# Attention maxima subtracted in PSUM by matmuls of 128 rows, eight banks for layer 0's spreads, and more zero matmuls ahead of each layer's first exponential

## The chip, the cores and the metric

The kernel runs on the eight cores of one Trainium2 chip, one batch element on each, with no traffic between cores. The metric is the device time of the slowest core in microseconds. TensorE is called PE, VectorE DVE, ScalarE ACT, GpSimd POOL and SyncE SP, as in the profile.

## What is computed

A token block x of 256 x 128 goes through two gated layers. The reference, cut to what matters:

```python
x = x + tanh(g_xattn[0]) * attn0(layernorm(x), ctx)   # 16 heads of 8, three image chunks and causal text
x = x + tanh(g_ffn[0])   * fp6_linear(layernorm(x))   # both operands rounded to FP6 in blocks of 32
x = x + tanh(g_xattn[1]) * attn1(layernorm(x), ctx)   # 16 heads of 8, a bias and a mask per key
x = x + tanh(g_ffn[1])   * moe(layernorm(x))          # 8 experts 128 -> 512 -> 128, top 2, layer norm

def attn(q, k, v):                                    # per head
    scores = q @ k.T * 8 ** -0.5 + mask
    return softmax(scores) @ v
```

The softmax subtracts the maximum of each query's row before it takes the exponential.

## The kernel before, in words

Each engine has one program, written out by hand, and semaphores tie them together; nothing is reordered by a scheduler. The 16 heads of an attention are packed as 4 groups t of 4 heads i. Head i of a group has partitions 32i to 32i+31 of the tile `stacks_sb` (`qs`, `ks`): 8 rows of query or key in high and low parts, and further rows for the mask, the bias and, before the change, the maximum. A score matmul thus uses 32 rows of the array, and heads of different i use different rows.

The steps of an attention are these. `stack_spread` (L304 to L309) spreads projected queries and keys into PSUM, and ACT (`stack_column`, L624, L625) or DVE (L784, L787) copies them to `stacks_sb`. `query_scores` (L345, and L350 for the causal part) makes scores with queries on partitions, in the four banks `QS`, used as a ring; DVE takes their maxima (`maxima`: L796 and L797 in layer 0, L799 in layer 1) into `mxp`. When the four heads of a group are done, `max_rows` turns the maxima into a row by two matmuls against the negative identity (L358), and DVE adds that row into the queries (L805). Only then does `key_scores` (L372, L377) make the same scores with keys on partitions, in three banks `KS`, from which the maximum is already subtracted. ACT takes the exponential (L634), and `weigh` (L392) multiplies by the values into `W`. At the end `turn_weighted` transposes (L401), DVE divides by the sums (L832, L835) and `project` (L440, L444) gives the layer's output.

Layer 0 has 320 columns of scores a head (text queries see everything, image chunks only themselves), layer 1 512. Between the layers lies the FP6 linear (a chain of some 12 small DVE operations for each half), and behind layer 1 the experts (L464 to L489), with weights split in high and low parts: the high ones are copied by ACT (L611), the low ones subtracted by POOL (L1051).

`keep_warm(n, dst)` (L287) issues n matmuls of 128 rows and 256 columns on zeros. The table `WARM` gives their number at each place. It stands in places where PE waits for others. Before an attention's loop begins, layer 0 has four spreads done and layer 1 all eight.

## Time and profile before

| | us |
|---|---|
| median of 3 runs (lowest, highest) | 120.5 (119.71, 121.69) |
| the profiled execution: time | 120.22 |
| its span on the slowest core, 7 | 118.3 |
| spans of the eight cores | 113.5 to 118.3 |
| busy on core 7: PE, DVE, ACT, POOL | 98.7, 72.7, 54.8, 46.4 |

The profile is of one execution and shows its slowest core unless another is named. "Granted clock" is the share of 2.4 GHz that TensorE was given: 1.00 is 2.4 GHz, 0.50 is 1.2 GHz. The windows by stage are cut at the first query scores of each layer (14.79 and 56.75), the end of each layer's last exponential (34.77 and 76.26) and the ends of the norms' statistics (40.89, 49.09, 82.79).

### The profile page before, as it was taken

The numbers are of one execution on the slowest core, as the hardware profiler recorded it, in microseconds if no ns is written. First come the engines' busy times: TensorE is split into PE (matmuls) and PEld (weight loads), VectorE is DVE, ScalarE is ACT, GpSimd is POOL, SyncE is SP. The second block draws the span as 40 slices with busy tenths as digits, with TensorE's granted clock in tenths as the row PEclk, the third lists the DMA queues.
The fourth block names the chain that finished last, engine by engine and source line by source line (L and its number), as shares of the span: only waits on it lengthen the run. The fifth ranks groups of instructions, "written<-read, shape, count | busy, mean of one in ns | idle before, by whom it ended". The sixth has DMA issues, their size and how long they took to land.

```text
span 118.3 us, 2186 instructions; the slowest of 8 cores (113.5 to 118.3 us)
## 1 busy us (share of the span) xinstructions
PE 98.7 (83%) x768; PEld 80.8 (68%) x768; DVE 72.7 (61%) x225; ACT 54.8 (46%) x126; POOL 46.4 (39%) x68
## 2 busy tenths in 40 slices
PE   6948899999599892986499975997799999999750
PEld 6937798877475681862388544547599999999630
DVE  6714378465383796511685675214399949999862
ACT  0523262644851288331409197611279866667000
POOL 7519587855210052289950707000400013233330
PEclk9996785555557999555555599689999999999999
DMA  4896899992000000000000000000000000000001
GB/s 96 153 315 126 159 315 318 356 315 100 11 0 22 0 6 0 6 0 0 0 0 0 0 0 0 6 0 0 0 8 0 0 0 0 0 6 0 0 0 44
DMA packets 3388, 6.99 MB, mean 59 GB/s; under 512 B 785, under 2 KB 2066, under 8 KB 3250
## 3 DMA queue, kind: packets, MB, share of 16 engines
q1 hardware_dynamic: 3202, 6.67, 19.8%
q10 hardware_dynamic: 176, 0.18, 0.5%
q8 instruction: 6, 0.10, 0.3%
q14 instruction: 4, 0.03, 0.1%
HBM read 6.72 MB, written 0.13 MB: 58 GB/s over the span
## 4 chain that ended last, share of the span: by engine, by line
PE 59%; issue 14%; ACT 8%; DMA 6%; DVE 6%; POOL 3%; SPq 1%; POOLq 1%; DVEq 0%; ACTq 0%
PE QS L345 9%; DMA wqo<-in_qo 6%; PE W L392 6%; PE KS L372 3%; PE QS L464 3%; PE QS L470 3%; PE QS L467 3%; PE KS L487 3%; PE KS L287 3%; PE KS L298 3%; ACT w2h L611 2%; PE QS L358 2%; PE W L287 2%; PE KS L489 2%; PE KS L488 2%
## 5 line engine op out<-in xcount | busy, mean ns | idle before, releaser
L634 ACT ACTIVATE P<-KS 128x320 f32<-128x320 f32 (+1 forms) x30 | 13.7, 521 | 16.2 <-PE KS L372 8.2
L345 PE MATMUL QS<-stacks_sb 32*128 32x256 f32 (+1 forms) x64 | 15.0, 444 | 1.8 <-DVE mxp L799 1.0
L345 PEld LDWEIGHTS QS<-stacks_sb 32*128 32x128 f32 x64 | 10.9, 280 | 5.1 <-ACT stacks_sb L625 1.2
L956 DVE TENSOR_TENSOR stacks_sb<-P,stacks_sb 128x512 fp32r<-128x512 f32 x16 | 13.2, 823 | 0.6
L670 ACT ACTIVATE P<-QS,late 128x256 f32<-128x256 f32 x32 | 12.7, 496 | 0.0
L1051 POOL TENSOR_TENSOR w2l<-w2raw,w2h 128x1024 fp32r<-128x1024 f32 x4 | 9.4, 2358 | 7.9 <-ACT w2h L611 7.9
L372 PE MATMUL KS<-stacks_sb 32*128 32x256 f32 (+2 forms) x60 | 9.7, 418 | 3.1 <-DVE mxp L799 1.3
L287 PE MATMUL QS<-zeros 128*128 128x256 f32 x53 | 10.6, 363 | 1.2 <-DVE zeros L969 1.2
L392 PE MATMUL W<-P,vst 128*32 128x256 f32 (+2 forms) x128 | 11.4, 516 | 0.2 <-ACT P L634 0.2
L799 DVE TENSOR_REDUCE mxp<-QS 128x2 fp32r<-128x512 f32 x16 | 10.1, 684 | 2.0 <-PE QS L345 2.0
L1051 POOL TENSOR_TENSOR w1l<-w1raw,w1h 128x1024 fp32r<-128x1024 f32 x4 | 9.4, 2356 | 3.1 <-ACT w1h L611 3.1
L487 PE MATMUL KS<-stacks_sb,w2h 128*128 128x256 f32 x32 | 9.7, 304 | 0.7 <-DVE stacks_sb L956 0.7
L287 PEld LDWEIGHTS QS<-zeros 128*128 128x128 f32 x53 | 9.5, 265 | 1.2 <-DVE zeros L969 1.2
L372 PEld LDWEIGHTS KS<-stacks_sb 32*128 32x128 f32 x60 | 6.9, 274 | 4.2 <-DVE mxp L799 1.7
L464 PE MATMUL QS<-x3h,w1h 128*128 128x256 f32 x32 | 9.1, 283 | 0.0
L470 PE MATMUL QS<-x3l,w1h 128*128 128x256 f32 x32 | 9.0, 282 | 0.0
L467 PE MATMUL QS<-x3h,w1l 128*128 128x256 f32 x32 | 9.0, 280 | 0.0
L489 PE MATMUL KS<-stacks_sb,w2h 128*128 128x256 f32 x32 | 8.9, 279 | 0.0
L488 PE MATMUL KS<-stacks_sb,w2l 128*128 128x256 f32 x32 | 8.9, 279 | 0.0
L1150 POOL TENSOR_TENSOR w1raw<-w1raw 128x256 f32<-128x256 f32 x6 | 4.9, 812 | 9.9 <-DVE w1raw L965 9.8
L805 DVE TENSOR_TENSOR stacks_sb<-QS,stacks_sb 128x256 fp32r<-128x256 f32 x8 | 3.4, 424 | 8.5 <-PE QS L358 8.5
L287 PE MATMUL KS<-zeros 128*128 128x256 f32 x42 | 8.1, 342 | 0.0
(231 smaller groups left out, 235.3 us busy)
## 6 DMA issues: line engine op xcount, KB each, us to landing
w1raw<-in_w SPq DMA_DIRECT2D x4, 512.0 KB, 10.5
w2raw<-in_w SPq DMA_DIRECT2D x1, 2048.0 KB, 15.4
late<-in_late SPq DMA_DIRECT2D x1, 408.0 KB, 10.6
wkv<-in_kv SPq DMA_DIRECT2D x1, 320.0 KB, 10.9
wqo<-in_qo SPq DMA_DIRECT2D x1, 320.0 KB, 10.8
wqo<-in_qo SPq DMA_DIRECT2D x1, 256.0 KB, 6.8
wkv<-in_kv SPq DMA_DIRECT2D x1, 256.0 KB, 7.1
cin<-in_ctx ACTq DMA_DIRECT2D x1, 128.0 KB, 2.8
```

Source lines behind the costliest of these rows:

```text
L287: pe.matmul(dst, zeros[:, 0:128], zeros[:], start=start, stop=True, skip_group_check=True)
L345: last = pe.matmul(dst[:, at:at + nk], qs[l][r, t, qt * 128:qt * 128 + 128], ks[l][r, t, 0:nk], start=qt == 0, stop=True, skip_group_check ...
L372: last = pe.matmul(dst[:, b:e], ks[l][r, t, kt * 128:kt * 128 + 128], qs[l][r, t, a:z], start=kt == 0, stop=True, skip_group_check=True)
L392: last = pe.matmul(WV[t // 2][32 * i:32 * i + 32, a:z], vst[l][:, kt, NT * i + t], P[:, t % 2, i, b:e], start=(kt == 0 and t % 2 == 0), st ...
L464: pe.matmul(dst, w1h[:, w], x3h[:], start=True, stop=False)
L467: pe.matmul(dst, w1l[:, w], x3h[:], start=False, stop=False)
L470: pe.matmul(dst, w1h[:, w], x3l[:], start=False, stop=True).then_inc(s["h_ps"], 1)
L487: pe.matmul(dst, w2h[:, w], hh[:, e % 2, f], start=f == 0, stop=False)
L634: act.activation(P[:, t % 2, i, 0:cols], key_bank(n)[:, 0:cols], ACT.Exp, scale=SCALE).then_inc(s["exp_sb"], 1)
L670: act.activation(hr[:, e % 2, f], QS[:, 2 * (e % 2) + f // 2, (f % 2) * S:(f % 2) * S + S], ACT.Relu, bias=c("b1")[:, k:k + 1]).then_inc(s ...
L956: dve.tensor_tensor(hl[:, e % 2, f], hr[:, e % 2, f], hh[:, e % 2, f].bitcast(F32), ALU.subtract).then_inc(s["hl_sb"], 1)
L1051: pool.tensor_tensor(dst[:, h * n:h * n + n], src[:, h * n:h * n + n], hi[:, h * n:h * n + n].bitcast(F32), ALU.subtract).then_inc(s[signa ...
```

## The change

The maximum is no longer put into the queries. For every head two matmuls are added to the key scores in PSUM (`less_max`): the stationary operand is the column of that head's 128 row maxima, repeated 128 times, the moving one a negative identity, so each adds minus the maximum to every key's row. `mxp`, the row matmuls and DVE's addition go.

```diff
+            def less_max(l, n):
+
+                pe.wait_ge(s["max_sb"], counts(l, n))
+                dst = key_bank(n)
+                for qt in range(2):
+                    w = row_max[:, l, qt, n:n + 1].to_broadcast([128, 128])
+                    if l == 1:
+                        to = dst.rearrange("p (k q) -> p k q", k=2)[:, :, qt * 128:qt * 128 + 128]
+                        of = minus_eyes[:].rearrange("p (k q) -> p k q", k=2)[:, :, 0:128]
+                    elif qt == 0:
+                        to, of = dst[:, 0:128], minus_eyes[:, 0:128]
+                    else:
+                        to, of = dst[:, 128:320], minus_eyes[:, 128:320]
+                    last = pe.matmul(to, w, of, start=False, stop=True, skip_group_check=True)
```

The loop over heads now goes by pairs:

```diff
+            def attention(l):
+
+                for n in range(3):
+                    query_scores(l, n)
+                key_scores(l, 0)
+                keep_warm(WARM["first"][l], key_bank(0)[:, 0:S], start=False)
+                less_max(l, 0)
+                for p in range(H // 2):
+                    for n in (2 * p + 3, 2 * p + 4):
+                        if n < H:
+                            query_scores(l, n)
+                    for n in (2 * p + 1, 2 * p + 2):
+                        if n < H:
+                            key_scores(l, n)
+                    less_max(l, 2 * p + 1)
+                    if p >= 2:
+                        weigh(l, p // 2 - 1, p % 2)
+                    else:
+                        keep_warm(WARM["pair"][l], key_bank(2 * p + 2)[:, 0:S], start=False)
+                    if p < H // 2 - 1:
+                        less_max(l, 2 * p + 2)
```

`query_scores` of head n waits for the maximum of head n-3 (three banks), `key_scores` for the exponential of head n-4 (four banks). The halves of a group's weighing are spread over two pairs, and the exponential of head 15 comes in two halves.

Layer 0's eight spreads are all made before its loop, in eight different banks, keys first:

```diff
+            for kind in "kq":
+                pe.wait_ge(s[f"{kind}0_lo"], 1)
+                for t in range(NT):
+                    if (kind, t) == ("q", 3):
+                        pe.wait_ge(s["v0_sb"], 2)
                     stack_spread(kind, 0, t)
...
+            pe.wait_ge(s["rounded"], 3)
+            column_ready("k", 0, 0)
+            keep_warm(WARM["spread"][0], KS[:, 2, 0:S])
+            attention(0)
```

The numbers of zero matmuls, and the waits between which they stand:

```diff
+WARM = {'load': 24, 'x': 4, 'split': 7, 'spread': (4, 4), 'first': (6, 8), 'pair': (4, 4), 'weighed': 2, 'on': (3, 3),
+        'project': 4, 'x1': 4, 'step': 2, 'k1': 2, 'x2': 4, 'veps': 5, 'rstd': 3, 'xnT': 2, 'q1': 9, 'x3': 3, 'last': 2}
+CHAIN_WEIGHT, CHAIN_STEPS = 10, 10
```

In the FP6 chain four zeros follow the projection, four the residual, and two each of ten steps of DVE; then 2, 4, 5 and 3 ahead of the transposes, 2 after them, 9 ahead of the low half, 4 behind the spreads, and 8 behind the first key scores. Up to the first exponential of layer 0 there are 45 zeros for 31, and from there up to that of layer 1, leaving out those at the end of the attention loop, 65 for 32.

Further: the constants are loaded by ACT's queue and the key weights come ahead of the query weights on SP's; `wsel` is loaded early, into columns of `P` that layer 0 does not use. ACT no longer copies high parts between the heads: the first of w1 is copied by POOL, the others by ACT behind the attentions and in the FP6 chain. POOL makes its low parts accordingly:

```diff
             scaled_powers(0, "wdq_sb")
+            n = E * FB * 128 // 4
+            pool.wait_ge(s["w1_in0"], 16)
+            pool.tensor_copy(w1h[:, 0:n], w1raw[:, 0:n]).then_inc(s["first_w1h_sb"], 1)
+            low_part(w1l, w1raw, w1h, 0, "first_w1h_sb", 1, "w1l_sb")
...
+            for h in (1, 2, 3):
+                low_part(w1l, w1raw, w1h, h, "w1h_sb", h, "w1l_sb")
```

PE, layer 0, before: from the zeros ahead of the second row of maxima to the first key scores behind it.

```order
L287 MATMUL W<-zeros 128x256 x3
L358 MATMUL QS<-neg_eye,mxp 128x128 x2
L392 MATMUL W<-P,vst 32x192 x4
L392 MATMUL W<-P,vst 32x128 x4
L345 MATMUL QS<-stacks_sb 128x128
L345 MATMUL QS<-stacks_sb 128x256
L350 MATMUL QS<-causal,eye 128x64 x2
L372 MATMUL KS<-stacks_sb 128x192
L372 MATMUL KS<-stacks_sb 128x128
L377 MATMUL KS<-eye,causal 128x64 x2
```

Three more heads' key scores and three heads' query scores follow before the next row of maxima. PE, layer 0, now: the end of one pair in the middle of the loop (key scores of heads 5 and 6; L377 are the two matmuls of `less_max`).

```order
L356 MATMUL KS<-stacks_sb 128x192
L356 MATMUL KS<-stacks_sb 128x128
L361 MATMUL KS<-eye,causal 128x64 x2
L356 MATMUL KS<-stacks_sb 128x192
L356 MATMUL KS<-stacks_sb 128x128
L361 MATMUL KS<-eye,causal 128x64 x2
L377 MATMUL KS<-minus_eyes,row_max 128x128
L377 MATMUL KS<-minus_eyes,row_max 128x192
L394 MATMUL W<-P,vst 32x192 x4
L377 MATMUL KS<-minus_eyes,row_max 128x128
L377 MATMUL KS<-minus_eyes,row_max 128x192
```

Ahead of these stand the query scores of heads 7 and 8. So a pair has two heads' query scores, for heads that come later, two heads' key scores, and then the subtraction for one head, half a weighing, and the subtraction for the next; the row of maxima that stopped four heads at once is gone.

PE between the layers, before: from the spreads of layer 1's keys to its first query scores.

```order
L309 MATMUL KS<-w2l,spread_to 128x256 x2
L287 MATMUL KS<-zeros 128x256 x12
L449 MATMUL W<-cst,xn_lny 128x128 x2
L298 MATMUL KS<-xnT,natural_q 128x256
L309 MATMUL KS<-w2l,spread_to 128x256 x4
L309 MATMUL W<-w2l,spread_to 128x256 x2
L309 MATMUL KS<-w2l,spread_to 128x256 x2
L345 MATMUL QS<-stacks_sb 128x256 x14
```

The same place now, up to the zeros ahead of the first subtraction.

```order
L279 MATMUL KS<-zeros 128x256 x14
L446 MATMUL W<-cst,xn_lny 128x128 x2
L279 MATMUL KS<-zeros 128x256 x2
L290 MATMUL KS<-xnT,natural_q 128x256
L279 MATMUL QS<-zeros 128x256 x9
L301 MATMUL KS<-w2l,spread_to 128x256 x4
L301 MATMUL W<-w2l,spread_to 128x256 x2
L301 MATMUL KS<-w2l,spread_to 128x256 x2
L279 MATMUL QS<-zeros 128x256 x4
L336 MATMUL QS<-stacks_sb 128x256 x6
L356 MATMUL KS<-stacks_sb 128x256 x2
L279 MATMUL KS<-zeros 128x256 x8
```

The row of 12 zeros became one of 14 in four parts between waits, and 2, 9, 4 and 8 zeros stand where there were none.

## Rows read from the trace of the kernel before

**Rows 1.** All cores: span and mean granted clock.

```profile
core 0: 113.5 us, clock 0.823
...
core 7: 118.3 us, clock 0.798
```

**Rows 2.** Core 7 by stage: busy PE, PEld, DVE, ACT, POOL; then clock, DMA share, GB/s.

```profile
14.79:34.77 19.98, 18.76 (x200) 15.32 (x204) 12.65 (x47) 11.04 (x26) 11.73 (x14) 0.55 0.63 210
...
49.09:56.75 7.66, 5.44 (x28) 4.00 (x24) 1.74 (x5) 2.87 (x8) 6.69 (x5) 0.50 0.00 0
56.75:76.26 19.51, 16.55 (x124) 11.38 (x128) 12.17 (x23) 11.28 (x22) 8.69 (x4) 0.67 0.00 1
...
82.79:118.30 35.51, 29.71 (x229) 27.35 (x227) 27.35 (x73) 18.57 (x48) 7.74 (x10) 1.00 0.02 5
```

**Rows 3.** The same columns, core 0.

```profile
12.00:15.00 3.00, 2.96 (x41) 2.68 (x41) 2.32 (x9) 1.91 (x6) 0.18 (x1) 1.00 0.56 212
16.00:35.00 19.00, 17.78 (x185) 13.85 (x184) 10.69 (x42) 9.51 (x21) 12.15 (x16) 0.50 0.67 209
...
63.20:69.50 6.30, 4.34 (x47) 3.00 (x45) 3.79 (x7) 5.32 (x11) 2.36 (x1) 1.00 0.00 0
```

**Rows 4.** Timeline of core 7, ahead of layer 0: start, us, instructions, idle before.

```profile
13.02 0.45 PE L304 MATMUL W<-rows 4*128 4x256 f32 x1
...
14.79 0.53 PE L345 MATMUL QS<-stacks_sb 32*128 32x128 f32 x8 [0.36 <-ACT stacks_sb L625]
```

**Rows 5.** Timeline of core 7, layer 0, low clock.

```profile
22.33 0.52 PE L358 MATMUL QS<-neg_eye,mxp 128*128 128x128 f32 x2
...
22.78 1.30 PE L392 MATMUL W<-P,vst 128*32 128x192 f32 x16
...
23.23 0.28 DVE L796 TENSOR_REDUCE mxp<-QS 128x1 fp32r<-128x128 f32 x1
...
23.76 0.28 DVE L796 TENSOR_REDUCE mxp<-QS 128x1 fp32r<-128x128 f32 x1
...
24.00 0.47 PE L345 MATMUL QS<-stacks_sb 32*128 32x128 f32 x1
...
24.97 0.29 DVE L796 TENSOR_REDUCE mxp<-QS 128x1 fp32r<-128x128 f32 x1 [0.60 <-PE QS L350]
```

**Rows 6.** Timeline of core 7, layer 1, low clock.

```profile
57.68 3.08 DVE L799 TENSOR_REDUCE mxp<-QS 128x2 fp32r<-128x512 f32 x5 [0.98 <-PE QS L345]
...
65.11 1.94 PE L392 MATMUL W<-P,vst 128*32 128x256 f32 x16
```

**Rows 7.** Timeline of core 7, layer 1, full clock.

```profile
69.97 1.07 PE L392 MATMUL W<-P,vst 128*32 128x256 f32 x16 [0.16 <-ACT P L634]
...
70.97 0.38 PE L345 MATMUL QS<-stacks_sb 32*128 32x256 f32 x1
...
71.55 0.60 ACT L634 ACTIVATE P<-KS 128x512 f32<-128x512 f32 x1 [0.70 <-PE KS L372]
```

**Rows 8.** Timeline of core 7 between the layers.

```profile
41.63 2.63 PE L287 MATMUL KS<-zeros 128*128 128x256 f32 x20
...
49.17 2.93 PE L287 MATMUL KS<-zeros 128*128 128x256 f32 x12
...
53.05 1.19 PE L298 MATMUL KS<-xnT,natural_q 128*128 128x256 f32 x2 [0.52 <-issue]
```

**Rows 9.** Groups by form: line, shapes, count, busy us, mean ns, idle before.

```profile
L799 DVE TENSOR_REDUCE mxp<-QS 128x2 fp32r<-128x512 f32 x16 | 10.1, 684 | 2.0 <-PE QS L345 2.0
...
L1051 POOL TENSOR_TENSOR w2l<-w2raw,w2h 128x1024 fp32r<-128x1024 f32 x4 | 9.4, 2358 | 7.9 <-ACT w2h L611 7.9
```

**Rows 10.** Waits: who waited for whom, us in total, times, longest.

```profile
DVE stacks_sb L805 <- PE QS L358: 8.5, 8, 1.6
...
ACT pvs L611 <- PE W L392: 4.1, 2, 2.3
...
ACT onT L611 <- PE QS L440: 3.2, 2, 1.6
```

**Rows 11.** DMA issues: KB each, us from issue to landing.

```profile
wqo<-in_qo SPq DMA_DIRECT2D x1, 320.0 KB, 10.8
```

More of the change, by code:

```diff
@@ L40 @@
 NSEG = 4
-WARM = {'load': 22, 'x': 3, 'split': 6, 'rows': ({1: 3, 2: 3}, {1: 3, 2: 3}), 'weighed': 2, 'on': (3, 3), 'fp6': 20, 'lny': 12, 'lnz': 17, 'x3': 3, 'last': 2}
+WARM = {'load': 24, 'x': 4, 'split': 7, 'spread': (4, 4), 'first': (6, 8), 'pair': (4, 4), 'weighed': 2, 'on': (3, 3),
+        'project': 4, 'x1': 4, 'step': 2, 'k1': 2, 'x2': 4, 'veps': 5, 'rstd': 3, 'xnT': 2, 'q1': 9, 'x3': 3, 'last': 2}
+CHAIN_WEIGHT, CHAIN_STEPS = 10, 10
 def columns(widths):
@@ L352, in query_scores, with key_scores @@
                 last.then_inc(s["qscores_ps"], 1)
-            def max_rows(l, t):
-                pe.wait_ge(s["ring_free"], 20 * l + frees((t, 3)))
-                for qt in range(2):
-                    last = pe.matmul(half(ring(("rows", t)), qt), mxp[:, qt, t], neg_eye[:], start=True, stop=True)
-                last.then_inc(s["maxrow_ps"], 1)
-            def key_scores(l, t, i):
-                n = NT * t + i
-                pe.wait_ge(s["ring_free"], 20 * l + frees(("rows", t)))
-                if 3 <= n < NKEYS - 1:
-                    pe.wait_ge(s["exp_sb"], 16 * l + n - 2)
-                if l == 1 and n == 2:
-                    column_ready("q", 1, 3)
+            def key_scores(l, n):
+                t, i = n // NT, n % NT
+                if n >= 4:
+                    pe.wait_ge(s["exp_sb"], (H + 1) * l + n - 3)
+                else:
+                    column_ready(*((("k", 0, 0), ("q", 0, 1), ("q", 0, 2), ("q", 0, 3)) if l == 0 else
+                                   (("q", 1, 0), ("q", 1, 1), ("q", 1, 3), ("k", 1, 0)))[n])
                 r, dst = slice(32 * i, 32 * i + 32), key_bank(n)
@@ new lines, in weigh @@
+            def weigh(l, t, kt):
+                if kt == 0:
+                    pe.wait_ge(s["exp_sb"], (H + 1) * l + NT * t + 4)
+                    if t == 0:
+                        column_ready(*(("k", 0, 3), ("q", 1, 2))[l])
+                        pe.wait_ge(s[f"v{l}_sb"], 2 * (l + 1))
+                        pe.wait_ge(s["vst_set"], 4)
+                    if t == 2:
+                        pe.wait_ge(s["pvs_sb"], 2 * l + 1)
+                elif t == NT - 1:
+                    pe.wait_ge(s["exp_sb"], (H + 1) * (l + 1))
+                (a, z), (b, e) = q_range(l, kt), columns_of(l, kt)
+                for i in range(4):
+                    last = pe.matmul(WV[t // 2][32 * i:32 * i + 32, a:z], vst[l][:, kt, NT * i + t], P[:, t % 2, i, b:e],
+                                     start=(kt == 0 and t % 2 == 0), stop=(kt == 1 and t % 2 == 1), skip_group_check=True)
+                if kt == 1:
@@ L564, in _ @@
                 stack_spread("q", 1, t)
-            attention(1, lambda step: None)
+            keep_warm(WARM["spread"][1], QS[:, 1, 0:S])
+            attention(1)
             project(1)
-            keep_warm(WARM["lnz"], QS[:, 0, 0:S])
+            waiting("lnz", "x3_sb", QS[:, 0, 0:S])
             turn_normed("lnz", W)
```

259 lines of the change are left out of this document (100 added, 159 removed).

## Prediction

> **What bounds the kernel now.** The cores come first: core 7 sets the end at 118.3 us with a mean granted clock of 0.798, while core 0 needs 113.5 with 0.823 [rows 1]. So the time is that of one unlucky core, and TensorE's clock is part of its bad luck. Next the windows by stage of core 7 [rows 2]. Layer 0's heads take 19.98 us and layer 1's 19.51, a third of the span together. Neither DVE (12.65 and 12.17) nor ACT (11.04, 11.28) fills them, and PE looks busy (18.76, 16.55) at a granted clock of 0.55 and 0.67, that is, mostly at the lower level, 1.2 GHz. The expert part behind them takes 35.51 us at 1.00, and the change leaves it alone. Core 0 shows the same: full clock up to 15 us, 0.50 from 16 to 35 with PE busy 17.78 of 19.00 us, and 1.00 again in the second half of layer 1 [rows 3].
>
> Inside a quarter of layer 0 (four heads) the timeline shows why no engine is full [rows 5]: two matmuls turn the maxima into rows, DVE waits for them and adds them into the queries, and only then may key scores and exponentials start; the heads that DVE could reduce meanwhile wait for the banks. The eight waits of DVE come to 8.5 us, up to 1.6 each [rows 10]. So each quarter is a round trip PE, DVE, PE, ACT, stretched by the low clock.
>
> **The change part by part.** Everything is summed against the profiled execution: span 118.3, time 120.2, so 1.9 lie around the span; the median of the runs shown is 120.5, 0.3 more.
>
> Prices of one operation, low clock / full clock. Zeros of 256 columns: 2.93 / 12 = 0.24 and 2.63 / 20 = 0.13 [rows 8]. The new subtraction matmuls (M) use all 128 rows of the array as zeros do. In layer 0 they have 128 or 192 columns, and two of 128 start 0.45 before the next group [rows 5], 0.22 each at the low clock; in layer 1 they have 256 columns, priced as zeros, 0.24. At full clock I take 0.13 for both; below that they can't be bounded by a row, so zero is the other end for what overlaps. A weighing matmul: 1.30 / 16 = 0.08 low in layer 0 [rows 5], 1.94 / 16 = 0.12 low [rows 6] and 1.07 / 16 = 0.067 full [rows 7] in layer 1. The scores of four heads: at most 24.97 - 24.00 = 0.97 low [rows 5], at most 71.55 - 70.97 = 0.58 full [rows 7], both with the way to the next engine; inside a stream I take 0.8 and 0.45. DVE's maximum of a head: 23.76 - 23.23 = 0.53 in layer 0 [rows 5], 3.08 / 5 = 0.62 in layer 1 [rows 6].
>
> The new loop does a pair of heads at a time: scores of four heads, four M, four weighings. PE needs at full clock 0.45 + 0.52 + 0.27 = 1.24 a pair, at the low clock 0.8 + 0.88 + 0.32 = 2.0 in layer 0 and 0.8 + 0.96 + 0.48 = 2.24 in layer 1. DVE needs 1.06 and 1.24. Three banks let DVE run ahead, and PE asks for query scores two heads ahead of the maxima that it needs (the loop in the diff), so the larger of the two numbers sets the pace and not their sum. Here a page bears on the price of the scores. The row says 0.97 us for four heads on four row groups. The Trainium skill, "TensorE: Matmul & The Clock Gate", section on packing small matmuls, says that tiles on different row groups start some 4 ns apart, so four heads would cost about what one does. By that the low pair would be shorter by about 0.4 and layer 0 at the low clock by some 3 us; the row speaks against it, and the sum goes by the row.
>
> 1. *Up to the first query scores.* Before, four spreads ran from 13.02, and the first scores came at 14.79 after 0.36 of waiting for a column [rows 4], so four spreads cost 1.41. Now eight stand ahead: +1.4. Four more zeros fill that wait (0.5 to 1.0, less 0.36), and the seventh zero in the split adds 0.13 to 0.24. Keys' weights now are second in SP's queue and the constants have moved to ACT's, which I put at -0.4 (one issue slot; between 0 and -0.8, since the arrivals vary between cores). Sum +1.3. What the split of the last two spreads cost inside the loop is returned in the next item.
>
> 2. *Layer 0's heads, 19.98 now.* Full clock: three queries and a key 0.5, six zeros 0.8, first M 0.3, eight pairs of 1.24 = 9.9, zeros in two pairs instead of weighings 0.5, last exponential 0.5; 12.5, so -7.5. Low clock: 0.97 + 1.44 + 0.44 + 16.0 + 1.3 + 0.5, less 0.6 for the last pair without query scores: 20.0, a change of nothing. So everything that this part brings hangs on the clock.
>
> 3. *Its end.* ACT waited 4.1 us in two waits, 2.3 the longer, between the last exponential and the weighted values [rows 10], since 16 to 32 weighings stood behind it. Now four do, and the last exponential comes in halves: some 0.5 each. -1.3 in layer 0, -1.8 in layer 1.
>
> 4. *The chain up to layer 1.* The FP6 steps are DVE's, and 28 zeros between them are in nobody's way: 0. The 12 zeros ahead of the transposes become 14, but begin a column later; 14 x 0.13 = 1.8 against 2.93 now [rows 8] just makes up for the later start. Then 49.09 to 56.75 ran at 0.50 [rows 2]: the projection alone 1.19 for two [rows 8], and transposes and spreads; at full clock about -1.1. At the low clock the longer runs of zeros (2, 9 and 4 more) cost instead: 15 x 0.24, less what waits hide, about +2.1.
>
> 5. *Layer 1's heads, 19.51 now.* Full clock: 0.5 + 8 zeros 1.0 + 0.3 + 8 x 1.24 = 9.9 + 0.6 = 12.3, so -7.2. Low: 1.0 + 1.9 + 0.5 + 8 x 2.24 + 1.0, less 0.4, = 21.9, so +2.4.
>
> 6. *What moves on ACT and POOL.* One high part of w2 goes behind layer 1's last copy on ACT (about 1.05), in front of the copy of the transposed result, for which ACT now waits 1.6 [rows 10]; POOL then owes one low part, 2.36 [rows 9], before it can take the root of the next norm. 3.4 us. That root came due at 82.79, 6.5 after the last exponential at 76.26 [rows 2], of which 2.3 and 0.4 are the wait and the copy, so 3.8 after it: free by 0.4, and a cost of up to 2 if either is late. On POOL three more low parts stand in the stretch of layer 1, 16.5 us in all, which still ends before. In layer 0 DVE finishes the maxima at about 24, and next takes weights whose DMA was issued at about 13.4 and needs 10.8 us [rows 11]; that floor lies within 0.3 us of item 2 at full clock, so no gain beyond it can be had there.
>
> Sum at full clock everywhere: 120.2 + 1.3 - 7.5 - 1.3 - 1.1 - 7.2 - 1.8 = 102.6. The opening of each layer is likeliest to fall into a low stretch on one of eight cores: 7 + 4 + 6 zeros or 9 + 4 + 8 at 0.11 more each, half of them, about 1 us. **Forecast: 103.5.**
>
> **Which clock.** On core 0 the clock fell behind a stretch of spreads and scores alone (12 to 15 us), and it stayed full from 63.2 to 69.5 with weighings, zeros and M among the scores [rows 3, 7]. The new loop has in every pair four M and four weighings or zeros, a larger part of PE's time than either stretch had. That is why I take full clock. Against it: layer 0 had three zeros and 16 weighings a quarter and stayed at 0.50 for 19 us, and weighings and M are narrower there than in layer 1. The Trainium skill, same page, section "Why this matters for your kernels", says to keep TensorE busy without gaps to have the full clock. The trace disagrees: 17.78 of 19.00 us busy at 0.50 [rows 3]. By the page the clock would have been full before too, and item 2 would gain less.
>
> **The rivals.**
> - *Layer 0 stays low, layer 1 is full.* For it: the 19 us at 0.50 on core 0 [rows 3]. Item 2 gives 0 in place of -7.5: 102.6 + 7.5 = 110.1.
> - *Low in both, and so slower.* PE becomes the bound with more work in it than before: 32 M of 128 rows a layer for eight, and twice the zeros. 120.2 + 1.5 + 0 - 1.3 + 2.1 + 2.4 - 1.8 = 123.1. It decides where a pair costs PE more than a quarter's half costs now, some 2.4 us; at full clock PE is at 1.24, at the low one 2.24 plus zeros. Against it: in layer 1 the clock rose even before the change.
> - *A serial chain.* If PE's order made each head wait for its own maximum, a head would take 0.45 + 0.62 + 0.5 and both layers 25 us: 130. The loop puts PE two heads ahead, so it gets 1 in 100, within the low case's share.
> - *POOL or DMA late (item 6).* The root of lnz waits up to 2 us: 105.5.
> - *Cheaper than priced.* M's hidden behind other matmuls, both layers at DVE's pace (8 x 1.06 and 8 x 1.24): 99.5.
>
> **How the numbers follow.** Forecast 0.50, layer 0 low 0.20, POOL or DMA late 0.12, cheaper 0.08, low in both or serial 0.06, and 0.04 that gains and costs meet within 2%, about what a measurement of this kernel can tell from no change. Leaving out two in ten, the range is 98.5 to 111. Faster by over 2%: 0.90.
>
> **What would show it.** Right: granted clock near 1.00 in both layers on most cores, a pair of exponentials every 1.1 to 1.3 us, DVE's reductions back to back, layer 0's heads in 12 to 13 us and layer 1's too, ACT's wait for the weighings under 0.6. Wrong: 0.50 through layer 0 (then pairs of 2.0), a wait of POOL's root on low parts, or M's far dearer than zeros.

## The result, and the profile after

The changed kernel took **113.36 us** (median of 10 runs, 111.75 to 115.02) against 120.33 (119.16 to 121.76): ratio **0.9437**, 95% interval 0.9371 to 0.9504. Forecast were 103.5 and a range of 98.5 to 111. Of 17 us, 7 came. (Some executions are slower than the others, with one or more cores at a lower clock; the ratios with an interval leave them out, and the medians don't.)

The cores of the profiled run (span, mean granted clock), to be held against [rows 1]:

```profile
core 0: 108.8 us, clock 0.943
...
core 7: 111.4 us, clock 0.944
```

Core 7 by stage, with the columns and the milestones of [rows 2]: query scores of layer 0 to its last exponential; to x1's variance; to x2's; to layer 1's query scores; its heads; to x3's variance; the expert part.

```profile
14.00:29.18 15.18, 15.18 (x225) 11.76 (x224) 10.77 (x40) 7.99 (x21) 6.98 (x13) 1.00 0.76 263
29.18:36.93 7.75, 4.81 (x35) 3.60 (x33) 6.26 (x19) 1.87 (x5) 3.59 (x3) 0.82 0.01 2
36.93:47.79 10.86, 9.86 (x59) 8.48 (x57) 6.73 (x35) 6.62 (x13) 2.46 (x5) 0.66 0.00 1
47.79:53.85 6.06, 5.26 (x42) 4.56 (x42) 1.74 (x5) 3.27 (x9) 5.09 (x4) 1.00 0.00 0
53.85:70.08 16.23, 16.23 (x163) 10.67 (x162) 10.32 (x16) 10.74 (x20) 10.35 (x5) 1.00 0.01 2
70.08:75.66 5.58, 4.46 (x37) 2.85 (x36) 2.45 (x12) 1.72 (x4) 2.34 (x1) 1.00 0.00 0
75.66:111.40 35.74, 30.24 (x231) 27.77 (x229) 27.40 (x73) 18.55 (x48) 7.72 (x10) 0.97 0.02 5
```

The same stages of the kernel before, and those that the forecast's sum of 102.6 adds up to (us, core 7; 102.6 less the 1.9 around the span is 100.7):

```
stage                    before  forecast  after   missed by
start of query scores     14.79    16.1    14.00     -2.1
layer 0's heads           19.98    12.5    15.18     +2.7
to x1's variance           6.1      4.8     7.75     +2.9
to x2's variance           8.2      8.2    10.86     +2.7
to layer 1's scores        7.66     6.6     6.06     -0.5
layer 1's heads           19.51    12.3    16.23     +3.9
to x3's variance           6.5      4.7     5.58     +0.9
rest                      35.51    35.5    35.74     +0.2
```

The last column adds up to 10.7, which is 111.4 less 100.7. Two things are to be seen. The clock is 1.00 through both layers, where it was 0.55 and 0.67: the step on which everything hung held. And the heads still are 6.6 too long in sum, with TensorE busy all the time (15.18 of 15.18, 16.23 of 16.23), while the stages between the layers are 5.6 too long, with a clock that now falls there.

**Between the layers.** Timeline of core 7 behind layer 0 (start, duration, what, idle before). L888 is one FP6 step on 128x128 numbers, L1048 GpSimd's low part of w1.

```profile
30.49 2.35 POOL L1048 TENSOR_TENSOR w1l<-w1raw,w1h 128x1024 fp32r<-128x1024 f32 x1
30.53 2.47 DVE L888 TENSOR_TENSOR yq<-yq,ib 128x128 f32<-128x128 f32 x1
...
33.46 0.35 DVE L833 TENSOR_TENSOR on<-QS,rsum 128x64 f32<-128x64 f32 x2
...
33.74 0.46 PE L437 MATMUL QS<-cst,on 128*128 128x128 f32 x2 [2.39 <-DVE on L833]
```

Both inputs of the VectorE step lie in SBUF. It began 0.04 after the GpSimd one and ended 0.16 behind it: 2.47 us, where the shortest of its kind took 0.28. Queued behind it on VectorE is the second half of the quotient `on`, and for that TensorE stood idle 2.39. All eight cores show the 2.47 or 2.48. The same engine's maxima out of PSUM are not touched: before the change two such low parts ran in the middle of them, one from 27.89 to 30.25:

```profile
28.18 0.28 DVE L796 TENSOR_REDUCE mxp<-QS 128x1 fp32r<-128x128 f32 x1
28.38 0.41 DVE L797 TENSOR_REDUCE mxp<-QS 128x1 fp32r<-128x256 f32 x1
```

The change moved the low part from there to behind the powers of the weight's scales, which GpSimd makes at 29.03, and so onto the steps that the path goes through. On core 7 the clock falls at 34, after that idle time, and stays at half until 44; on the others it falls at 31 to 34. What that costs is seen at 39 to 45 on core 7:

```profile
40.40 4.79 PE L279 MATMUL KS<-zeros 128*128 128x256 f32 x24
...
41.47 0.60 DVE L902 SCALAR_TENSOR_TENSOR xd<-yq,eighth,pq 128x128 f32<-128x128 f32 x2
...
45.02 0.38 PE L284 MATMUL KS<-cst,xd 128*128 128x128 f32 x2
```

The rounded x is ready at 42.07, but 24 zeros of 0.20 each (10 steps' pairs and 4) stand in TensorE's queue, since values and k came late and slowly through it: 3 us lost.

**In the heads.** TensorE on core 7 in layer 1 at full clock: L377 the product that subtracts the maxima of one head (two matmuls, together called M here), L279 zeros, L336 and L356 query and key scores, L394 weighing. First a pair with zeros, then one with half a weighing.

```profile
57.92 0.50 PE L377 MATMUL QS<-minus_eyes,row_max 128*128 128x256 f32 x2
58.26 0.65 PE L279 MATMUL KS<-zeros 128*128 128x256 f32 x4
58.74 0.40 PE L377 MATMUL KS<-minus_eyes,row_max 128*128 128x256 f32 x2
59.07 0.39 PE L336 MATMUL QS<-stacks_sb 32*128 32x256 f32 x2
...
59.51 0.50 PE L377 MATMUL KS<-minus_eyes,row_max 128*128 128x256 f32 x2
59.95 0.64 PE L394 MATMUL W<-P,vst 128*32 128x256 f32 x8
60.52 0.51 PE L377 MATMUL KS<-minus_eyes,row_max 128*128 128x256 f32 x2
60.95 0.39 PE L336 MATMUL QS<-stacks_sb 32*128 32x256 f32 x2
```

Read the starts, not the durations, which overlap. Scores take 59.51 - 59.07 = 0.44. An M beside zeros, which also use the whole array, takes 0.33 or 0.34; between scores and weighing it takes 0.44 (59.51 to 59.95) and 0.43 (60.52 to 60.95). Half a weighing is x8, not x4, and takes 0.57. Together 1.88 a pair, where 1.24 were forecast. In layer 0 a pair of this kind takes 1.66 or 1.76, since one half of a weighing has 128 columns (0.36) and the other 192 (0.46). In an unbroken row each further matmul of an M adds 0.12, as a zero does; it is the short groups that cost more.

**The start.** On core 7's timeline the eight spreads begin at 12.17, the four zeros behind them at 13.36 after 0.18 of waiting, the scores at 14.00. All eight are done within 1.2, where four took 1.41 in [rows 4] and twice that had been reckoned. Two things differ: the first matmuls of four spreads now start within 0.03 us of each other, where before a spread began when the one ahead of it was under way, and before the clock was still rising there (0.50 up to 13.02, 0.87 from 13.02 to 13.66). How much each is worth is not shown.

**ACT's waits** (in total, times, longest), to be held against [rows 10]:

```profile
ACT onT L621 <- PE QS L437: 3.4, 2, 2.8
...
ACT pvs L621 <- PE W L394: 2.2, 2, 1.3
```

The wait for weighted values fell from 4.1 to 2.2, not to 1.0, and the one behind the quotient did not shrink at all: it holds the 2.4 of the held step.

### The profile page after: what moved, and what is told of

It reads as the page before. It is cut to its first block, busy times and chain, and to the rows that moved or that the text cites. A ratio compares the mean times of both kernels' runs of the same rounds, so it can differ in the third digit from the quotient of the medians.

```text
span 111.4 us, 2346 instructions; the slowest of 8 cores (108.2 to 111.4 us)
## 1 busy us (share of the span) xinstructions
PE 96.9 (87%) x864; PEld 79.4 (71%) x864; DVE 71.3 (64%) x217; ACT 55.2 (50%) x126; POOL 48.1 (43%) x71
## 4 chain that ended last, share of the span: by engine, by line
PE 71%; DVE 8%; DMA 7%; issue 5%; ACT 4%; SPq 1%; POOLq 1%; POOL 1%; DVEq 0%
PE KS L279 10%; PE KS L377 8%; DMA wqo<-in_qo 7%; PE W L394 6%; PE QS L336 6%; PE QS L279 4%; PE QS L472 3%; PE QS L478 3%; PE KS L495 3%; PE QS L475 3%; PE QS L377 3%; PE KS L497 3%; PE KS L496 3%; DVE yq L888 2%; PE KS L290 2%
## 5 line engine op out<-in xcount | busy, mean ns | idle before, releaser
L279 PE MATMUL KS<-zeros 128*128 128x256 f32 x84 | 14.9, 322 | 1.1 <-ACT stacks_sb L634 1.1
L279 PE MATMUL QS<-zeros 128*128 128x256 f32 x71 | 14.3, 352 | 1.6 <-DVE zeros L967 1.2
L279 PEld LDWEIGHTS KS<-zeros 128*128 128x128 f32 x84 | 12.7, 222 | 2.3 <-ACT stacks_sb L634 1.1
L279 PEld LDWEIGHTS QS<-zeros 128*128 128x128 f32 x71 | 12.1, 246 | 2.3 <-DVE zeros L967 1.2
L1048 POOL TENSOR_TENSOR w2l<-w2raw,w2h 128x1024 fp32r<-128x1024 f32 x4 | 9.4, 2358 | 8.7 <-ACT w2h L621 8.7
L812 DVE TENSOR_REDUCE row_max<-QS 128x2 fp32r<-128x512 f32 x16 | 10.3, 688 | 3.8 <-PE QS L336 3.6
L377 PE MATMUL KS<-minus_eyes,row_max 128*128 128x256 f32 (+2 forms) x48 | 11.0, 310 | 0.0
L377 PEld LDWEIGHTS KS<-minus_eyes,row_max 128*128 128x128 f32 x48 | 7.2, 187 | 4.1 <-DVE row_max L812 2.1
L1048 POOL TENSOR_TENSOR w1l<-w1raw,w1h 128x1024 fp32r<-128x1024 f32 x4 | 9.4, 2367 | 0.1
L394 PE MATMUL W<-P,vst 128*32 128x256 f32 (+2 forms) x128 | 8.5, 350 | 0.0
L336 PE MATMUL QS<-stacks_sb 32*128 32x256 f32 (+1 forms) x64 | 8.1, 326 | 0.0
L356 PE MATMUL KS<-stacks_sb 32*128 32x256 f32 (+2 forms) x48 | 7.4, 309 | 0.0
```

The source lines that it names most:

```text
L279: pe.matmul(dst, zeros[:, 0:128], zeros[:], start=start, stop=True, skip_group_check=True)
L336: last = pe.matmul(dst[:, at:at + nk], qs[l][r, t, qt * 128:qt * 128 + 128], ks[l][r, t, 0:nk], start=qt == 0, stop=True, skip_group_check ...
L377: last = pe.matmul(to, w, of, start=False, stop=True, skip_group_check=True)
L394: last = pe.matmul(WV[t // 2][32 * i:32 * i + 32, a:z], vst[l][:, kt, NT * i + t], P[:, t % 2, i, b:e], start=(kt == 0 and t % 2 == 0), st ...
L1048: pool.tensor_tensor(dst[:, h * n:h * n + n], src[:, h * n:h * n + n], hi[:, h * n:h * n + n].bitcast(F32), ALU.subtract).then_inc(s[signa ...
```

## The experiments

Sixteen kernels, most of them edits of the changed one. Given are the median of each and, in brackets, that of the kernel before on the same chip; for the changed kernel that is 113.4 (120.3), a ratio of 0.944. The changed kernel was not run again on the other chips, and the kernel before took 119.45 to 120.73 on them, so differences of the medians are uncertain by about 1 us.

**Where the time between the layers goes.** GpSimd's cast and low part moved ahead of the powers:

```diff
+            pool.wait_ge(s["w1_in0"], 16)
+            pool.tensor_copy(w1h[:, 0:n], w1raw[:, 0:n])...
+            low_part(w1l, w1raw, w1h, 0, "first_w1h_sb", 1, "w1l_sb")
             scaled_powers(0, "wdq_sb")
-            pool.wait_ge(s["w1_in0"], 16)
...
```

> GpSimd's cast and low part of the first quarter of w1 stand ahead of the weight's powers instead of behind them, so they fall into the 7.6 us in which GpSimd was idle (21.4 to 29.0). Theory A (a VectorE tensor_tensor stands still for the whole of a GpSimd tensor_tensor that began just ahead of it): the L888 step of 2.47 us falls back to about 0.3, the on products and TensorE's second projection come 2.2 us earlier, and the kernel gains 2.0 to 2.5 (113.4 to about 111.2). Rival 1 (the low part stops whatever VectorE does): the 2.35 us come back as one long maximum in layer 0, and the gain is under 0.5. Rival 2 (TensorE's second turned half was late for another reason): L888 is short, but on starts at the old time, and the gain is 0.

Measured: 111.25 (119.45), 109.5 to 117.4; the ratio of the medians is 0.931. L888 is back at 0.29. Six cores keep the full clock up to layer 1, and take 8.04 from x1's to x2's variance; cores 1 and 2 fall and take 9.9. Core 0 and core 1, same columns as above:

```profile
33.07:41.11 8.04, 6.89 (x55) 5.44 (x55) 6.74 (x35) 6.29 (x12) 2.46 (x5) 1.00 0.00 1
```

```profile
34.07:43.96 9.89, 8.89 (x57) 7.68 (x56) 6.74 (x35) 6.30 (x12) 2.46 (x5) 0.69 0.00 1
```

So theory A stands for the size of the held step. The two stages are linked: without the idle time most clocks stay up, and there the 24 zeros don't delay anybody. But rival 1 is partly true. On five cores the early low part now holds a copy right behind the maxima, as on core 1:

```profile
25.18 0.42 DVE L810 TENSOR_REDUCE row_max<-QS 128x1 fp32r<-128x256 f32 x1
25.51 0.22 DVE L777 COPY natural_k<-wkv 128x128 f32<-128x128 f32 x1
25.53 2.42 POOL L1048 TENSOR_TENSOR w1l<-w1raw,w1h 128x1024 fp32r<-128x1024 f32 x1
25.64 2.39 DVE L777 COPY natural_q<-wqo 128x128 f32<-128x128 f32 x1
```

The copy ahead, which began before the GpSimd operation, took 0.22. Next, no zeros between the FP6 steps (`'step': 2` becomes `'step': 0`):

> The 10 waits inside the FP6 steps keep their places but have no zeros between them (2 x 10 zeros out, all others stay). Theory B (zeros queued at the low clock hold TensorE back when the rounded x is ready at 42.1): the FP6 transposes start at 42.2 instead of 45.0 on core 7, and the kernel gains 2 to 3 us there, about 1.5 on the median. Rival (the zeros between the steps bring the clock back sooner, and that is worth as much): the low spell grows from 34 to 45 to at least 34 to 49, values and k of layer 1 run at half speed, and the gain is within 0.5 or a loss of up to 2.

Measured: 113.69 (119.45), ratio 0.956 (0.929 to 0.982), no difference from 0.944 that can be told. The rival is right on the balance, theory B on the mechanism. Core 7, x1's to x2's variance and x2's to layer 1's scores:

```profile
35.51:44.67 9.16, 7.41 (x39) 5.57 (x37) 6.82 (x34) 6.38 (x12) 2.45 (x5) 0.50 0.01 3
44.67:52.71 8.04, 7.22 (x45) 6.28 (x42) 1.74 (x5) 3.48 (x9) 7.07 (x5) 0.69 0.00 0
```

The first stage is 1.7 shorter than in the changed kernel, the turning now starting when xd is ready; but the clock stays at half until 47 to 51 by core, and the second stage is 2.0 longer. Both edits together:

> GpSimd's cast and low part early, and no zeros between the FP6 steps. With the early low part alone six of eight cores kept the full clock and went from x1's to x2's variance in 8.0, the two that fell took 9.9; without the step zeros alone all fell, until 51. Theory H (zeros between the steps cost nothing as long as the clock is full, and they are what keeps it full there): without them it falls on all cores at about 34 to 37 and stays low to about 50, and the time is 111.5 to 113 instead of 111.2. Rival (with the 2.4 us of idle time gone the clock stays by itself): 109 to 110.

Measured: 113.86 (120.73), 110.8 to 120.8. In the profiled run all cores fall, at 32 to 38, and stay low until 46 to 49, where with the zeros six of eight stayed up. Theory H holds for the clock: between the steps the zeros keep it, once the idle time is gone. The times spread too much to say what that is worth.

Ten zeros ahead of the turning of `on`, with this and the order of products below in it (`'on': (3, 3)` becomes `(10, 3)`), after the kernel with those two edits alone:

> Both earlier edits together: GpSimd's cast and low part ahead of the weight's powers, and the two products of a pair adjacent. Theories A and C (two causes at two places, of 2.1 and 2.2 each alone): the gains add, 113.4 - 4.3 = about 109.1, cores that keep the full clock show spans near 102. Rival (the earlier end of the heads meets the low part of w1 or the kv1 and qo1 weights, and the second gain is lost there): 110.5 to 111.2.

> The kernel with both edits, and 10 instead of 3 zeros ahead of the turning of on, where TensorE stands idle for 1.2 us. With the first edit alone two cores of eight still fell to half clock from 34 to 42 and took 2 to 3 us longer than the six that did not. Theory E (that idle time is what lets the clock fall on them, since it is the longest one ahead of the spell): no core falls there, the slowest core comes down to the others, 107 to 108. Rival (the 7 zeros are queued ahead of the turning and cost 0.3 to 0.5 in both layers, and the clock falls on some cores as before): 109 to 110.

Measured: 110.20 and 107.89 (120.3). By the medians the first two gains do not quite add (109.1 was expected); as ratios of medians (0.942 changed, 0.931 with each, 0.916 with both) they do. Cores 1, 2 and 7 still fell at 30 to 32. With the ten zeros no core falls ahead of 40, as theory E has it, but five fall at 40 to 42 for 3.4 us (the trace doesn't show the six at 44 to 45 of which the next expectation speaks). There TensorE had been idle for 0.9 us behind x2, waiting for a column of k. So 7 zeros went ahead of that wait and 6 of the 14 behind it were left out, once with and once without the zeros of the first two pairs:

> The kernel with both edits and 10 zeros ahead of the turning of on; and in the stage behind x2 6 of the 14 zeros that stood behind the wait for k's column are left out and 7 put ahead of that wait, where TensorE was idle for 0.9 us. In the kernel it starts from, the clock fell on six of eight cores at 44 to 45 for 4 us, and where it had fallen the 14 zeros took 3.4 us and the normed x2 (ready at 41.2) was turned at 43.2. Theory E again (idle stretches of TensorE ahead of the fall let it happen, and zeros matter only through that and by standing in the way): no fall or a later one, the turning starts at 41.4, the way from x2's variance to the first query scores falls from 6.1-7.5 to 5.3-5.6, and the time goes from 107.9 to about 106.3. Rival (the stage is set by GpSimd's root and the column copies of ScalarE, not by TensorE): 107.5 to 108.

> The same kernel, also without the four zeros in each of the first two pairs. In the changed kernel their removal made the heads 0.75 and 0.63 shorter but moved the fall of the clock 2 us ahead on one core. Theory G (they are not what keeps the clock in the heads): 1.0 to 1.4 less than with them, about 105.2. Rival (they cover for the idle time behind layer 0): the clock falls from 29 to 41 on some cores and the time is 108 or more.

Measured: 110.14 and 108.87 (120.73). The first expectation missed with both its numbers; of the second the rival's came true (108 or more, and the clock low from 32 on cores 2 and 3), but the first kernel, with those zeros, shows the same fall on core 2. The stage itself did what it should (5.37 in place of 6.05 to 7.5), and seven cores of the first ended at 100.9 to 104.2. Core 2 ended at 108.0. In the other three executions the slowest core, 0, 4 and 0 again, ended at 107.5 to 108.5. Core 2's GpSimd and then its VectorE, first kernel:

```profile
26.88 2.38 POOL L1049 TENSOR_TENSOR w1l<-w1raw,w1h 128x1024 fp32r<-128x1024 f32 x1
```

```profile
27.11 2.18 DVE L869 TENSOR_SCALAR scl<-bmax 128x4 f32<-128x4 f32 x1
29.32 0.18 DVE L872 RECIPROCAL rscl<-scl 128x4 f32<-128x4 f32 x1
```

A step on four numbers a row takes 2.18 instead of 0.17. On this core the low part began 2 to 5 us later than on the others, so the early place was not early enough; TensorE then waited 2.01 for `on`, its clock fell at 32, and one core set the time of the kernel. The same step was held for 2.0 on two other cores, whose clock stayed up. Hence the low part was moved the other way, behind r2, into layer 1's maxima:

```diff
             with_bias(r2, x2, gbo[1], 5, "r2_sb")
+            pool.tensor_copy(w1h[:, 0:n], w1raw[:, 0:n])...
+            low_part(w1l, w1raw, w1h, 0, "first_w1h_sb", 1, "w1l_sb")
             for h in (1, 2, 3):
```

> The changed kernel with GpSimd's cast and low part of the first quarter of w1 behind r2, ahead of the other three low parts, so that they fall into layer 1's maxima. Theory A (a GpSimd tensor_tensor holds VectorE's work on SBUF, but not its maxima out of PSUM): no VectorE instruction over 1 us ahead of layer 1, the maxima of layer 1 still 0.64 to 0.65 each, and 2.1 to 3.5 less than the changed kernel, 110 to 111.3. Rival 1 (VectorE's L888 was long by itself or by something else that runs then): it stays at 2.4. Rival 2 (GpSimd has 3.4 us more to do in layer 1 and its root of lnz comes late): 112.5 or more.

Measured: **108.19** (119.78), 107.3 to 115.5, ratio 0.910 (0.903 to 0.917), from this one move. Core 7:

```profile
28.34 0.29 DVE L888 TENSOR_TENSOR yq<-yq,ib 128x128 f32<-128x128 f32 x1
...
49.08 1.29 DVE L812 TENSOR_REDUCE row_max<-QS 128x2 fp32r<-128x512 f32 x2
```

```profile
43.95 9.39 POOL L1048 TENSOR_TENSOR w1l<-w1raw,w1h 128x1024 fp32r<-128x1024 f32 x4
```

```profile
27.23:32.47 5.24, 4.44 (x38) 3.17 (x37) 3.88 (x19) 2.19 (x5) 0.24 (x1) 1.00 0.29 117
32.47:40.48 8.01, 6.88 (x55) 5.43 (x55) 6.71 (x35) 6.29 (x12) 2.64 (x5) 1.00 0.01 2
```

Under four low parts in a row the maxima take 0.64 each as without. The two stages went from 7.75 and 10.86 to 5.24 and 8.01, 5.4 in sum, and the median from 113.4 to 108.2 (by the ratios the gain is 4.0 us). No core falls ahead of 40, and no VectorE instruction ahead of layer 1 is over 1 us on any core. That is more than the 2.1 to 3.5 expected: about half of the 5.4 is the held step, and the other half is the clock, with the zeros that stood in the way at half speed.

**Where the time in the heads goes.** The two M of a pair adjacent, the half weighing behind both (from the third pair on):

```diff
                     less_max(l, 2 * p + 1)
-                    if p >= 2:
-                        weigh(l, p // 2 - 1, p % 2)
-                    else:
+                    if p < 2:
                         keep_warm(...)
                     if p < H // 2 - 1:
                         less_max(l, 2 * p + 2)
+                    if p >= 2:
+                        weigh(l, p // 2 - 1, p % 2)
```

> From the third pair on, the two maxima's products of a pair stand next to each other and the half weighing comes behind both (it stood between them). Theory C (each change between a product over all 128 rows and one over 32 rows costs TensorE about 0.2 us, as 0.22 for two products ahead of zeros against 0.40 to 0.44 ahead of 32-row products): one change fewer in each of 6 pairs of a layer, so a pair falls from 1.66-1.77 to about 1.5 in layer 0 and from 1.89 to about 1.7 in layer 1, and the kernel gains 2.0 to 2.5. Rival 1 (the pair is set by VectorE's maxima, whose next count the second product now waits for earlier): the gain is under 0.5. Rival 2 (the exponentials get their second product 0.2 to 0.5 us sooner, the first of the next pair later, and the buffers come free as before): no change.

Measured: **111.15** (119.45), ratio 0.942 (0.928 to 0.956). That is not to be told from the changed kernel's 0.944; the gain is shown by the stages. Core 7's heads take 14.30 and 15.27 for 15.18 and 16.23, and layer 0's 14.3 to 14.5 on all eight cores for 15.2 to 15.6. Layer 1, core 7:

```profile
62.01 0.50 PE L377 MATMUL QS<-minus_eyes,row_max 128*128 128x256 f32 x2
62.35 0.39 PE L377 MATMUL KS<-minus_eyes,row_max 128*128 128x256 f32 x2
62.67 0.64 PE L394 MATMUL W<-P,vst 128*32 128x256 f32 x8
...
63.68 0.50 PE L377 MATMUL KS<-minus_eyes,row_max 128*128 128x256 f32 x2
```

Two adjacent M take 0.66 instead of 0.87, and a pair 1.67 instead of 1.88: 0.21 for one change of kind. (What the expectation gives as 0.22 ahead of zeros is the distance between the two M; up to the zeros it is 0.33 or 0.34, as above.) The last pair of a layer has only one M, so the edit bears on ten pairs and not twelve: 2.1, of which the heads gave 1.84. Then one change more, by key scores of the second head between the first M and the weighing:

> The changed kernel, with the products of the third and later pairs in another order and nothing added: key scores of the first head, its product of maxima, key scores of the second head, the half weighing, the second product. That makes five changes between 128-row and smaller tiles in a pair instead of four, where the kernel with both products adjacent had three. Theory C (0.2 for each change): each of the 12 pairs 0.1 to 0.2 longer, layer 0 15.2 to about 16.1, layer 1 16.2 to about 17.2, the kernel 113.4 to about 115.5. Rival (the gain of the adjacent order came from the exponentials getting their second bank sooner): here the first exponential of each pair gets its product sooner, and the heads are the same or shorter.

Measured: 119.90 (120.73). In layer 1, at full clock, core 7's heads take 18.33, so 0.42 more in each of five pairs: an M between two groups of scores takes its 0.43 again, and the key scores of one head alone take 0.43, as much as the scores of four heads in one group. The direction of theory C holds and its size was too small: what is added is the whole price of one more group. In layer 0 the clock fell on all cores between 20 and 23, though all the zeros stood in their places, which makes up the rest. The heads became longer, where the rival had them the same or shorter.

Each half weighing of six issued twice (`for i in range(4)` a second time, for t below 3):

> The changed kernel with each half weighing of the pairs issued twice (6 halves in each layer, 4 matmuls more each; numerators and sums are both doubled, so the quotient stays). It measures what one half costs on TensorE by itself. As the forecast had it (4 records each, 0.067 to 0.08): 0.27 to 0.32 in a half in layer 0 and 0.3 in layer 1, 12 halves 3.5, if nothing hides them. Theory F (P and vst are plain 4-byte floats, so that each matmul is two passes of TensorE and a half is 8 records): 0.25 to 0.35 in layer 0 with its shorter rows, 0.4 to 0.5 in layer 1, in all 4.0 to 5.0. Rival (VectorE's maxima or the exponentials set the pair, not TensorE): under 2.

Measured: 117.12 (120.3), ratio 0.975 (0.961 to 0.988), 3.8 more: heads 16.60 and 18.36, 1.42 and 2.13 more. Five of the six halves stand ahead of the last exponential, with which the heads end, so that is 0.28 and 0.43 for a half. Layer 1, core 7, L397 being the second issue:

```profile
60.72 0.64 PE L394 MATMUL W<-P,vst 128*32 128x256 f32 x8
61.17 0.61 PE L397 MATMUL W<-P,vst 128*32 128x256 f32 x8
61.72 0.50 PE L377 MATMUL KS<-minus_eyes,row_max 128*128 128x256 f32 x2
```

So a half costs 0.45 beside its own kind in layer 1, as theory F had it, and 0.28 in layer 0, about the forecast's 0.27. The sum alone could not tell them apart, the starts could. They also answer the rival that the maxima set the pair: here VectorE waits 1.0 us in each pair instead of 0.6, and the scores still follow M by 0.43.

**Which zeros hold the clock.** First all those of the heads left out, then those of the first two pairs alone:

> The zeros of the heads alone are taken out: those ahead of layer 0's and 1's first scores (4, 4), ahead of the first product of maxima (6, 8) and in the first two pairs (4 each). Theory D (the full clock in the heads comes from them): the clock falls to half for several us in layer 0, in layer 1 or both, the pair there takes 2.0 to 2.9 us, and the kernel loses 4 to 10 us against the changed one. Rival (the heads' own work keeps the clock, since from the third pair on there are no zeros and the clock stays full): the kernel stays within 1 us, or gains up to 1.5 by the zeros' own time (22 zeros, 0.11 to 0.13 each, 2.6 us, of which half stood on TensorE's path).

> The changed kernel without the four zeros in each of the first two pairs of a layer (16 in all); those ahead of the heads and ahead of the first product of maxima stay. Without all the zeros of the heads the clock fell at 16 and at 54. Theory G (the zeros ahead of the heads decide, the pairs' own work keeps the clock afterwards): the clock stays full in both layers, each pair without zeros is up to 0.4 shorter, and the kernel gains 0 to 1.2. Rival (the first two pairs without zeros are too idle, since they have no weighing yet): the clock falls within 2 to 4 us of the first pairs in at least one layer, and the kernel loses 5 to 14.

Measured: 127.31 (119.45) and 113.12 (120.3, runs of 110.9 to 117.3). Without any, core 7's heads:

```profile
11.23:32.16 20.93, 20.54 (x209) 14.60 (x209) 10.77 (x40) 7.92 (x21) 10.21 (x20) 0.59 0.75 229
...
52.71:75.68 22.97, 22.42 (x144) 12.98 (x144) 10.23 (x16) 10.55 (x21) 10.34 (x5) 0.57 0.00 1
```

Theory D stands, and costs more than it said: the clock falls at 12 to 15 on all cores and again at 56 to 60 (not at 16 and 54, as the second expectation has it), and the kernel is 14 us slower than with 38 matmuls on zeros more. Without the pairs' zeros alone the heads keep the clock in the profiled run and are 14.42 and 15.60 on core 7, 0.76 and 0.63 shorter (theory G); but the fall behind layer 0 starts just ahead of 30 on three cores, and the median hardly moves. Nor is theory G safe: in the second of the two kernels with moved zeros above, which also lacks the pairs' zeros, core 5's clock fell at 21.7, in layer 0's heads, after TensorE had been idle for 1.27:

```profile
11.28:29.62 18.34, 17.07 (x216) 12.80 (x215) 12.25 (x39) 7.49 (x21) 11.62 (x18) 0.78 0.77 274
```

**All of it together,** all with the low part late: the adjacent products and the ten zeros; the moved zeros behind x2 as well; and without the pairs' zeros.

> The low part late, the two products of a pair adjacent, and 10 zeros ahead of the turning of on. Theory A and E: with the hold gone also on the latest core, no core falls at 29 to 34 any more; the gains add, 113.4 - 2.2 (order) - 2.5 to 3.5 (hold and clock) - 1: 106.0 to 107.5. Rival (the falls are the chip's own and come on single cores whatever VectorE does): 108 to 110.

> As the kernel with the low part late, the adjacent products and the 10 zeros, and with the zeros behind x2 moved: 7 ahead of the wait for k's column, 6 of 14 left out behind it. By the traces of the earlier pair (5.4 against 6.05 to 7.5 from x2's variance to the first query scores) 0.7 less on a core whose clock is full and up to 2 less on the slowest, 105 to 106.5. Rival: the same within 0.5.

> The same without the zeros of the first two pairs. If they hold no clock, 1.0 to 1.3 less, 104 to 105.3; if the clock falls on some cores at 27 to 31 without them, 107 or more.

Measured, on one chip: 107.32, **105.36** and 108.00 (119.78); ratios 0.906 (0.896 to 0.917), 0.889 (0.884 to 0.895), 0.882 (0.872 to 0.892). The first two are as expected, though the first can't be told from the late low part alone (0.910). In the first no core falls ahead of 39. The second is the best kernel here by its median: five of six runs within 105.0 to 105.5, all cores at 101.8 to 103.3. The third is faster where nothing goes wrong (103.9) but ran from there to 115.1, so that each of its two expectations fits some executions; in its profiled run seven cores end at 100.5 to 101.4 and core 1, whose clock is low from 31 to 42, at 106.3. The stages of the second on core 7:

```profile
12.46:26.75 14.29, 14.29 (x225) 11.37 (x224) 10.75 (x40) 7.60 (x21) 8.33 (x17) 1.00 0.98 322
26.75:32.34 5.59, 5.04 (x45) 3.92 (x44) 3.88 (x19) 2.19 (x5) 0.40 (x1) 1.00 0.11 44
32.34:40.34 8.00, 7.31 (x59) 5.92 (x60) 6.71 (x34) 6.28 (x12) 2.63 (x5) 1.00 0.01 2
40.34:45.72 5.38, 5.08 (x41) 4.21 (x39) 1.74 (x5) 3.29 (x9) 4.33 (x4) 1.00 0.00 0
45.72:60.98 15.26, 15.26 (x163) 10.37 (x162) 10.32 (x16) 10.27 (x20) 14.48 (x7) 1.00 0.01 2
```

## Why the prediction was wrong

**Held.** *Which clock*: full in both layers. The reason given for it, M and weighings in every pair, was not enough by itself: the kernel without the heads' zeros has them all and stays at half for 20 us and more (0.59 and 0.57 over the layers). The sign, and *item 6*: the last low part ended at 75.21, and GpSimd then waited 0.7 for VectorE's variance. The expert part kept its 35.5. TensorE sets the pair, as said; but VectorE's maxima were not back to back: it waited 0.5 to 0.6 in each pair for query scores.

**Low-clock prices: near by luck.** The kernel without zeros took 20.9 and 23.0 for the heads, and 20.0 and 21.9 had been reckoned. But that sum has zeros in it which this kernel has not, and part of each layer ran at full clock. A pair at the low clock took 2.8 or 3.0 in layer 0 and 3.2 in layer 1, for 2.0 and 2.24.

**Item 1, +1.3, was -0.8 on core 7.** Its price of a spread, a quarter of 1.41, was read where the clock was still rising and one spread followed the other; eight together took less than four had. The start also moves with the arrival of the weights, 11.1 to 14.0 over the cores of the profiled run.

**Items 2 and 5, the price of a pair (failed; 6.6 us).** 0.45 + 0.52 + 0.27 = 1.24 became 0.51 + 0.79 + 0.36 = 1.66 (or 1.76) in layer 0 and 0.44 + 0.87 + 0.57 = 1.88 in layer 1. The scores were right, 0.51 and 0.44. The prediction held a row against the statement that four heads on four row groups cost about what one does; the runs bear it out (0.43 for one head's key scores alone), and what it had wrong there was only that the price would then be 0.4 lower. M was priced as zeros, by their 0.13 in a stream. That holds for its shape (0.12 in an unbroken row) and not for its place, between products of another shape. There two matmuls cost 0.43 and not 0.26, and 0.33 as soon as they have neighbours of their own kind. "M's far dearer than zeros" was one of the prediction's own signs of being wrong. The weighing's 4 records were 8 (of 0.067 forecast, 0.056 measured in layer 1, 0.035 in layer 0), plus 0.12 for the change. [Rows 7] showed x16 for the eight matmuls that the code issues there, so the doubling could be read ahead of time. The Trainium skill, "TensorEngine Tiling (Array Packing)", section "Key Properties", says that changing the tiling mode, not only the tile, drains TensorE. The 0.43 against 0.33 agrees. The cause of the extra 0.1 stays open: M's weight load (0.19) starts 0.11 ahead of its matmul in an unbroken row and together with it behind scores, and no run here tells that apart from a drain.

**Item 3 (size).** -1.3 and -1.8 rested on waits of 0.5 for the last weighings; they were 0.94 and 1.31, since the last two halves are 16 records and not 8. 1.25 in all.

**Item 4, "in nobody's way: 0" (failed; 2.7), and a step that was never written (2.5).** The prediction asked of POOL's moves only whether the root of lnz would be late, and of the zeros only what they do at full clock. The low part of w1 had moved from the maxima to the FP6 steps. It held one of them for 2.2 us more; that made TensorE idle, the clock fell, and at half clock the zeros *were* in the way. Moving the low part alone brings both terms back: 7.75 to 5.24 (4.8 forecast) and 10.86 to 8.01 (8.2 forecast). The Trainium skill, "SBUF — State Buffer", section "Who interferes with whom", names the rule: VectorE and GpSimd share a port pair as an exclusive lock, which the one that issues first has for its whole instruction; a VectorE operation with two SBUF inputs then waits, copies and tensor_scalar can, tensor_reduce never does. All four agree with the rows here: 2.47, 2.39, 2.18, and maxima of 0.41 and 0.64 untouched. (These maxima read PSUM; one that reads SBUF was not run.) The order of GpSimd's queue, read against VectorE's, would have shown it ahead of time.

**A rival's sum.** "Both layers at DVE's pace" was put at 99.5. With 8 x 1.06 in place of 8 x 1.24 in layer 0, and layer 1 unchanged, the sum of 102.6 falls only to 101.2.

With the held step and one change of kind gone and the zeros in better places the kernel takes 105.4. That this is close to 103.5 is in part luck: the heads of core 7 are still 1.8 and 3.0 us longer than forecast, and the start comes 3.6 earlier.

## What to carry to other kernels

Price a matmul by the start-to-start distance beside the neighbours that it will have, not by its like in a stream, and keep products of one tiling next to each other; count records and not calls. When work moves on GpSimd, write down which VectorE instructions run beside it in the new place: put its long SBUF operations under reductions out of PSUM. Zeros for the clock paid here where TensorE was about to idle, and only where they were done before the work behind them was ready. On eight cores look at the one that comes last: one held step there cost 4 us, 108.0 against 104.2 on the next slowest core.

## What the runs showed of the hardware that was not expected

- A VectorE operation of four numbers a row waits as long for GpSimd as one of 128: 2.18 instead of 0.17.
- Where the clock falls, the loss is larger than the idle time before it: 2.4 us idle, and 2.8 more in the next stage than on cores that kept the clock (10.86 against 8.04).
- Leaving out 38 matmuls of zeros cost 14 us, at a granted clock of 0.59 and 0.57 in the two layers.
- Key scores of one head between other kinds of products took 0.43, the scores of four heads in one group 0.44.
